# A mixture-of-experts block on one core: 16-bit pairs in the routing, fewer constant matmuls, the gates built later, and two output buffers

## The diff under test

The batches of constant matmuls shrink: 10, 10 and 10 in the last three steps of the attention pipeline become 5, 4 + 2 and 8; 22 after the ranks become 16; 26 ahead of slot 0 become 11. Slot and row numbers are kept as two equal f16 values side by side, so that the comparisons that make pick_a, pick_b and the products read and write f16 alone, two neighbours at a time. The computation of the gates (VectorE's probabilities, three products, TensorE's 16 matmuls, four small operations) stood ahead of layer 1 of slots 0 and 1; now VectorE's part stands in step 0, and TensorE's in step 1 behind layer 1 of slot 2 and ahead of layer 2 of slot 1. Layer 2's output has two banks and two row buffers, each with its own scatter semaphore (not shown), so that layer 2 of a slot waits for the output before the last. ScalarE's load of the square-root table moves behind two copies, and the rows of slot 2 are normalised between the two halves of slot 0's hidden values.

```diff
@@ -47,6 +47,7 @@
 AHEAD = 4
+WARM_TAIL = (5, 4, 8)
 PSC = 4096.0
@@ -188,18 +192,19 @@
-        slot_b = sb("slot_b", [P, TILES])
+        pair_a = sb("pair_a", [P, TILES, 2], F16)
+        pair_b = sb("pair_b", [P, TILES, 2], F16)
         pick_b = work_b[:, :].bitcast(F16).rearrange("p (t n) -> p t n", t=TILES)
-        picked = v_blk[:, :, :, :].rearrange("p b j n -> p (b j n)").bitcast(F16)[:, 0:TILES * 4 * SLOTS].rearrange(
-            "p (t n a) -> p t n a", t=TILES, n=4)
+        picked = v_blk[:, :, :, :].rearrange("p b j n -> p (b j n)").bitcast(F16)[:, 0:TILES * 4 * EVEN].rearrange(
+            "p (n t a) -> p n t a", t=TILES, n=4)
...
             "p (n s c t) -> p n s c t", n=2, s=2, c=DC)
-        p_parts = sb("p_parts", [P, 3, TILES], F16)
-        table = sb("table", [P, 3, SLOTS])
+        p_parts = sb("p_parts", [P, 3, TILES, 2], F16)
+        table = sb("table", [P, 3, EVEN])
@@ -623,6 +630,8 @@
                         ps_x[:, lo * D:hi * D], ACT.Copy).then_inc(copied_x, 1)
+                if i == TILES:
+                    load_sqrt()
                 if i == -1:
@@ -655,8 +664,6 @@
                     nc.scalar.activation(tanh_g[:, :], gates_sb[:, :], ACT.Tanh).then_inc(tanh_ready, 1)
-                if i == TILES:
-                    load_sqrt()
                 if i == TILES + 1:
@@ -698,10 +709,10 @@
                         hidden(0)
+                        deviation()
                     hidden(1)
-                if slot(a + 3):
-                    act.wait_ge(var3, a + 4)
-                    nc.scalar.activation(std3[:, :], std3[:, :], ACT.Sqrt).then_inc(std3_ready, 1)
+                if slot(a + 3) and not x_first:
+                    deviation()
@@ -928,22 +939,33 @@
                                                 ALU.mult, ALU.add))
-            link(route, nc.vector.tensor_scalar(slot_a[:, :], slot_a[:, :], MAGIC, MAGIC, ALU.add, ALU.subtract))
-            link(route, nc.vector.scalar_tensor_tensor(slot_b[:, :], slot_a[:, :], -float(P), pos[:, :],
+            def twice(v):
+                return v.unsqueeze(2).to_broadcast([P, TILES, 2])
+
+            def in_pairs(v, tiles, n):
+
+                return v.unsqueeze(2).to_broadcast([P, tiles, n // 2, 2])
+
+            link(route, nc.vector.tensor_scalar(pair_a[:, :, :], twice(slot_a[:, :]), MAGIC, MAGIC, ALU.add,
+                                                ALU.subtract))
+            link(route, nc.vector.scalar_tensor_tensor(pair_b[:, :, :], pair_a[:, :, :], -float(P), twice(pos[:, :]),
                                                        ALU.mult, ALU.add))
             link(route, nc.vector.tensor_tensor(
-                pick_a[:, :, :], slot_a[:, :].unsqueeze(2).to_broadcast([P, TILES, SLOTS]),
-                c32_sb[:, C_SLOT:C_SLOT + SLOTS].unsqueeze(1).to_broadcast([P, TILES, SLOTS]), ALU.is_equal))
+                pick_a.rearrange("p t (a i) -> p t a i", i=2), in_pairs(pair_a[:, :, :], TILES, EVEN),
+                c16_sb[:, H_SLOT:H_SLOT + EVEN].rearrange("p (a i) -> p a i", i=2).unsqueeze(1).to_broadcast(
+                    [P, TILES, EVEN // 2, 2]), ALU.is_equal))
             nc.vector.tensor_tensor(
-                picked[:, :, 0, :], pick_a[:, :, :],
-                c32_sb[:, C_VAL:C_VAL + TILES].unsqueeze(2).to_broadcast([P, TILES, SLOTS]), ALU.mult
-            ).then_inc(picks_ready, 1)
+                picked[:, 0, :, :].rearrange("p t (a i) -> p t a i", i=2),
+                pick_a.rearrange("p t (a i) -> p t a i", i=2),
+                in_pairs(c16_sb[:, H_VAL:H_VAL + 2 * TILES].rearrange("p (t i) -> p t i", i=2), TILES, EVEN),
+                ALU.mult).then_inc(picks_ready, 1)
             for t in range(0, TILES, TPB):
                 nc.vector.tensor_tensor(
-                    pick_b[:, t:t + TPB, :],
-                    c16_sb[:, H_IOTA:H_IOTA + P].unsqueeze(1).to_broadcast([P, TPB, P]),
-                    slot_b[:, t:t + TPB].unsqueeze(2).to_broadcast([P, TPB, P]), ALU.is_equal
+                    pick_b[:, t:t + TPB, :].rearrange("p t (n i) -> p t n i", i=2),
+                    c16_sb[:, H_IOTA:H_IOTA + P].rearrange("p (n i) -> p n i", i=2).unsqueeze(1).to_broadcast(
+                        [P, TPB, P // 2, 2]),
+                    in_pairs(pair_b[:, t:t + TPB, :], TPB, P), ALU.is_equal
                 ).then_inc(picks_ready, 1)
@@ -965,15 +987,30 @@
-            dve.wait_ge(lexp_ready, 1)
-            link(route, nc.vector.tensor_reduce(r_u[:, :], r_b[:, :, :], AX.X, ALU.add))
...
+            def gates_of_slots():
+
+                dve.wait_ge(lexp_ready, 1)
+                link(route, nc.vector.tensor_reduce(r_u[:, :], r_b[:, :, :], AX.X, ALU.add))
+                link(route, nc.vector.reciprocal(prob[:, :], r_u[:, :]))
+                link(route, nc.vector.tensor_copy(p_parts[:, 0, :, :], twice(prob[:, :])))
+                link(route, nc.vector.tensor_tensor(prob[:, :], prob[:, :], p_parts[:, 0, :, 0], ALU.subtract))
+                link(route, nc.vector.tensor_scalar(prob[:, :], prob[:, :], PSC, None, ALU.mult))
+                link(route, nc.vector.tensor_copy(p_parts[:, 1, :, :], twice(prob[:, :])))
+                link(route, nc.vector.tensor_tensor(p_parts[:, 2, :, :], twice(prob[:, :]), p_parts[:, 1, :, :],
+                                                    ALU.subtract))
+                for n in range(3):
+                    nc.vector.tensor_tensor(
+                        picked[:, 1 + n, :, :].rearrange("p t (a i) -> p t a i", i=2),
+                        pick_a.rearrange("p t (a i) -> p t a i", i=2),
+                        in_pairs(p_parts[:, n, :, :], TILES, EVEN), ALU.mult).then_inc(ppicks_ready, 1)
+                dve.wait_ge(ptable_made, 1)
+                link(route, nc.vector.tensor_copy(table[:, :, :], ps_gates))
+                link(route, nc.vector.tensor_tensor(table[:, 1, :], table[:, 1, :], table[:, 2, :], ALU.add))
+                link(route, nc.vector.scalar_tensor_tensor(table[:, 0, :], table[:, 1, :], 1.0 / PSC,
+                                                           table[:, 0, :], ALU.mult, ALU.add))
+                nc.vector.tensor_scalar(gate_p[:, :], table[:, 0, :], tanh_g[:, 1:2], 1.0 / (WSC * WSC),
+                                        ALU.mult, ALU.mult).then_inc(gate_p_ready, 1)
+                dve.wait_ge(gate_p_ready, 1)
@@ -992,9 +1029,25 @@
-                rows_late = isinstance(a, int) and a < 0
+                def normalise_slot():
+                    dve.wait_ge(std3_ready, a + 4)
+                    nc.vector.reciprocal(rstd3[:, :], std3[:, :]).then_inc(rs3, 1)
+                    dve.wait_ge(rs3, a + 4)
+                    if a + 3 > 0:
+                        dve.wait_ge(turned3, a + 3)
+                    nc.vector.tensor_scalar(xn[:, :], residual[:, a + 3, :], mv[:, 0:1], rstd3[:, :],
+                                            ALU.subtract, ALU.mult).then_inc(xn3_ready, 1)
+
+                def variance():
+                    nc.vector.bn_aggr(mv[:, :], stats[:, :]).then_inc(ag3, 1)
+                    dve.wait_ge(ag3, a + 4)
+                    nc.vector.tensor_scalar(std3[:, :], mv[:, 1:2], EPS, None, ALU.add).then_inc(var3, 1)
+
+                rows_late = a < -1
                 if slot(a + 3) and not rows_late:
                     slot_stats()
+                    if a == -1:
+                        variance()
                 if slot(a + 1) and a != -1:
@@ -1005,50 +1058,24 @@
                         low_of_hidden(0)
+                        normalise_slot()
                     low_of_hidden(1)
-                if slot(a + 3):
+                if slot(a + 3) and a != -1:
                     if rows_late:
                         slot_stats()
...
+                    variance()
+                    normalise_slot()
+                if a == 0:
+                    gates_of_slots()
                 if slot(a):
                     dve.wait_ge(y_made, a + 1)
-                    wait_past(dve, scattered, a * 16)
-                    nc.vector.scalar_tensor_tensor(y_rows[:, :], ps_y[:, 0:D], gate_p[:, bass.ds(a, 1)],
+                    wait_past(dve, scattered[odd], a // 2 * 16)
+                    nc.vector.scalar_tensor_tensor(y_rows[odd], ps_y[odd][:, 0:D], gate_p[:, bass.ds(a, 1)],
                                                    residual[:, a, :], ALU.mult, ALU.add
-            def before3(a):
-                if a == -1:
-
-                    for n in range(3):
-                        nc.vector.tensor_tensor(
-                            picked[:, :, 1 + n, :], pick_a[:, :, :],
-                            p_parts[:, n, :].unsqueeze(2).to_broadcast([P, TILES, SLOTS]), ALU.mult
-                        ).then_inc(ppicks_ready, 1)
...
-            pipeline3(step3, before3)
+            pipeline3(step3)
@@ -1124,6 +1151,8 @@
                     mm.then_inc(turned_x, 1)
+                if i == TILES:
+                    keep_warm(2, c16_sb[:, 0:C16_WARM])
```

(32 more changed lines are left out.)

## What the kernel has to compute

```python
x = x + tanh(g_xattn[0]) * xattn(layernorm(x), ctx, ctx, mask, WQ, bQ, WK, bK, WV, bV, WO, bO)
n = layernorm(x)                       # (2048, 256) as x_flat
probs = softmax(n @ w_gate + b_gate)   # 8 experts
route_p, route_idx = max(probs), argmax(probs)
h = relu(n @ W1[e] + b1[e])            # 256 -> 1024, for every expert e
y = h @ W2[e] + b2[e]                  # 1024 -> 256
x = x + tanh(g_ffn[0]) * y[route_idx] * route_p
```

## Baseline

| what | value |
|---|---|
| median of three runs | 309.12 us |
| the profiled execution's own time | 309.7 us |
| its span | 307.7 us |
| TensorE busy | 280.5 us (91%) |
| VectorE busy | 229.2 us (74%) |
| ScalarE busy | 187.6 us (61%) |
| GpSimd busy | 130.9 us (43%) |
| mean granted TensorE clock | 0.967 of full speed |
| chain that ended last | TensorE 67%, VectorE 17%, ScalarE 8% |

### Its profile

One profiled execution on the slowest core, in us unless ns is written; L12 is line 12 of the kernel. 1 busy time (PEld: TensorE's weight loads), 2 busy tenths in 40 slices (PEclk: granted clock), 3 DMA queues, 4 the chain that ended last, 5 costly groups with the idle time before them and its releaser, 6 DMA issues.

```text
span 307.7 us, 7978 instructions
## 1 busy us (share of the span) xinstructions
PE 280.5 (91%) x2810; PEld 243.7 (79%) x2810; DVE 229.2 (74%) x534; ACT 187.6 (61%) x447; POOL 130.9 (43%) x152
## 2 busy tenths in 40 slices
PE   6986988999999999998848899999999999999990
PEld 3665767888888988885425789999999999999980
DVE  4578576899999999876883877777776776777730
ACT  2267388889999999899201635645545556456420
POOL 3041153667767768789051023423324324233121
PEclk9998799999999999999778999999999999999997
DMA  6956134444553275810011011111111211111000
GB/s 171 322 195 221 44 113 154 156 153 156 170 170 141 66 240 175 283 34 17 3 38 47 2 36 36 38 54 28 55 46 36 60 39 46 34 39 53 15 2 0
DMA packets 20052, 28.38 MB, mean 92 GB/s; under 512 B 2717, under 2 KB 16671, under 8 KB 20016
## 3 DMA queue, kind: packets, MB, share of 16 engines
q1 hardware_dynamic: 16960, 21.97, 21.6%
q0 software_dynamic: 2240, 5.12, 5.8%
q10 hardware_dynamic: 816, 0.79, 0.8%
HBM read 23.67 MB, written 5.11 MB: 94 GB/s over the span
## 4 chain that ended last, share of the span: by engine, by line
PE 67%; DVE 17%; ACT 8%; issue 4%; DMA 1%; POOL 0%; SPq 0%; DVEq 0%; ACTq 0%
PE ps L1283 6%; PE ps L1310 6%; PE ps L1312 6%; PE ps L1284 6%; PE ps L1311 6%; PE ps L1286 6%; PE ps L1167 4%; PE ps L1139 4%; PE ps L1104 3%; PE ps L1059 3%; PE ps L1149 3%; PE ps L1133 2%; DVE row_max L805 2%; PE ps L1262 2%; DVE weights_even L797 1%
## 5 line engine op out<-in xcount | busy, mean ns | idle before, releaser
L543 POOL DMA_INDIRECT out<-weights_even,idx_out x23 | 23.3, 1015 | 92.7 <-DVE weights_even L1026 92.7
L687 ACT ACTIVATE w_qo<-ps,stage 128x128 f32<-128x128 f32 x184 | 52.3, 372 | 16.2 <-PE ps L1286 16.2
L1283 PE MATMUL ps<-xt_pair,weights_even 128*128 128x128 f16 x184 | 40.3, 219 | 1.3 <-DVE xt_pair L1002 1.2
L1284 PE MATMUL ps<-xt_pair,weights_even 128*128 128x128 f16 x184 | 40.3, 219 | 0.0
L1283 PE MATMUL ps<-xt_pair,weights_odd 128*128 128x128 f16 x184 | 40.3, 219 | 0.0
L1284 PE MATMUL ps<-xt_pair,weights_odd 128*128 128x128 f16 x184 | 40.3, 219 | 0.0
L1286 PE MATMUL ps<-xt_pair,weights_even 128*128 128x128 f16 x184 | 40.3, 219 | 0.0
L1286 PE MATMUL ps<-xt_pair,weights_odd 128*128 128x128 f16 x184 | 40.3, 219 | 0.0
L983 DVE CAST work_a<-w_qo 128x512 f16<-128x512 f32 x46 | 19.7, 427 | 24.4 <-DVE stats L991 14.8
L985 DVE TENSOR_TENSOR work_c<-w_qo,work_a 128x512 f16<-128x512 f32 x46 | 32.3, 703 | 1.6
L506 POOL TENSOR_TENSOR weights_even<-weights_odd,weights_even 128x256 f16<-128x256 f32 x32 | 22.5, 735 | 22.7 <-ACT weights_even L609 22.7
(11 more groups left out here) (188 smaller groups left out, 795.4 us busy)
## 6 DMA issues: line engine op xcount, KB each, us to landing
weights_odd<-w SPq DMA_DIRECT2D x16, 512.0 KB, 4.3
weights_even<-w SPq DMA_DIRECT2D x16, 512.0 KB, 3.9
x_rows<-x_now SPq DMA_DIRECT2D x16, 128.0 KB, 1.7
stage<-x SPq DMA_DIRECT2D x3, 512.0 KB, 9.1
stage<-x SPq DMA_DIRECT2D x2, 256.0 KB, 6.8
stage<-x_rows,idx_in POOLq DMA_INDIRECT x23, 3.0
out<-weights_even,idx_out POOLq DMA_INDIRECT x23, 2.5
work_a<-ctx ACTq DMA_DIRECT2D x1, 256.0 KB, 3.0
```

The costliest lines, as they stand in the source:

```text
L543: pool.indirect_dma_start(out, bass.IndirectOffsetOnAxis(ap=idx_out[:, a:a + 1], axis=0), y_rows[:, :], None, bounds_check=last_row, oob_i ...
L687: ins = nc.scalar.activation(h_full[:, cols], ps_h[1 - odd][:, cols], ACT.Relu, bias=b1_slots[:, f, bass.ds(a + 1, 1)])
L1283: pe.matmul(o, w_hi, x_hi[:, c, :], start=(c == 0), stop=False)
L1284: pe.matmul(o, w_hi, x_lo[:, c, :], start=False, stop=False)
```

## A guess before measuring

TensorE was taken to bound from slot 0 on, VectorE's routing and 26 constant matmuls before it. Gains 1.6 + 3.4 + 0.3 + 0.7 = 6.0 us gave 303.1; 0.9 charged for the clock made 304.0 (301.0 to 307.0).

## Measured

The kernel now needs 1.2% less time.

The changed kernel takes 304.45 us, the median of 20 runs (302.44 to 307.51); the kernel before takes 308.06 us over 20 runs (307.03 to 309.23). The ratio is 0.9877 with a 95% interval of 0.985 to 0.9905, so it is 1.2% faster. (The ratios leave out runs more than 1.5% above the fastest of the same kernel.) The profiled execution took 303.39 us where that of before took 309.7 us, so the two profiled executions differ by 6.3 us and the medians by 3.6 us. The spread of the runs explains part of that. The trace of before is of an execution longer than any of that kernel's 20 runs.

The account below looks back on a forecast made before the run.

Parts of the forecast that it names:

- Batch ahead of slot 0: Ahead of slot 0's turning: eleven constant matmuls in place of 26 end at about 162.4, gaining 3.4 us.
- the low clock that would then fall on layer 1 of slot 0: Part of layer 1 of slot 0 may run at 1.2 GHz after only 11 constant matmuls; 0.9 us charged.
- The picks in pairs of f16: VectorE's routing chain: f16 pairs double the rate of the comparisons, 3.6 us becoming about 2.0, a gain of 1.6 us.
- The gates: Their matmuls and VectorE's waits leave the front, but VectorE's chain and the same 0.68 us return in step 1: zero.
- The two banks: Last slot's layer 2: its 0.58 us wait for the row before goes, about 0.7 us with the drain.
- The tail's smaller batches and the moved table load: Attention tail and ScalarE's table load: together a gain of 0.3 us, an estimate.
- The forecast's way to no gain: Low clock lasts through layer 1 of slots 0 and 1, costing 5.4 us, and pairs bring nothing: 309.2 us.

## Looking back

### Why the prediction was nearly right in time, and where it was wrong

The forecast was 304.0 us (301.0 to 307.0), the measured median 304.45. That the two are so close is partly luck. The forecast started from 309.12, a median of three runs, and the kernel before is at 308.06 over 20, so its start was 1.1 us too high; and it foresaw a gain of 5.1 us where 3.6 came, so its gain was 1.5 us too large. The changed kernel's runs lie in two groups, the lower from 302.3 to 304.8 us and the upper, a third of them, from 306.5 to 307.5.

The main cause of the gain is the batch of constant matmuls ahead of slot 0: with 11 in place of 26 and nothing else changed, the kernel before went from 308.42 to 306.29 us (four runs; by the interval of the ratio the gain is 1.4 to 3.1 us), and with 26 put back into the changed kernel it went from 304.0 to 306.34. So it is worth 2.1 to 2.3 us. Slot 0's rows were ready 3.8 us before TensorE turned (transposed) them in the trace of before; after the change it is 0.2 us.

- **Batch ahead of slot 0, forecast 3.4 us, less 0.9 us for the low clock that would then fall on layer 1 of slot 0.** The mechanism is right in both parts: forecast 2.5 us net, measured 2.1. In the profile of the kernel before with 11, TensorE turned slot 0's rows 3.4 us sooner behind the index table, as forecast, but 34 of the 48 matmuls of layer 1 then ran at half clock, and with the turning this gave back 2.0 us. The low clock reached layer 1 of slot 0 in three of the five profiles with 11 and nothing in the gap; in the two of them that are of the changed kernel or a variant of it the stretch from that layer to layer 2 of slot 2 took 21.2 to 21.3 us in place of 20.0. So 0.9 us was too small for an execution in which it happens, and about right over all (an estimate: three of five profiles, at 1.2 to 2.0 us each). What the 26 cost differs by execution too: they took 7.07 us in the trace of before, which is of a long execution, and 5.75 us in a profile of the changed kernel with 26, where the clock rose sooner.
- **The gap ahead of slot 0 filled.** With 16 more constant matmuls in the gap in front of that batch, where TensorE waits, the clock stayed at 1.00 in the profile and the median was 302.33 us, against 304.0 for the changed kernel in the same set of runs. Four runs each, which overlap, do not show how much this is worth. That the filling keeps the clock up is likely, not shown: in one profile with the gap left open the clock stayed at 1.00 behind it as well.
- **The picks in pairs of f16, forecast 1.6 us.** The forecast took the doubled rate to turn 3.6 us into 2.0; half of 3.6 is 1.8. From the first comparison to the index table it took 3.88 us before (151.90 to 155.78) and 2.44 after (151.56 to 154.00): 1.44 us. This is read from the two traces; no run had the pairs alone. Operations of 512 elements went from 0.684 to 0.416 us, not to half, as a part of each does not depend on its length: before, 368 elements took 0.545 us and 512 took 0.684, so on a straight line (an estimate) about 0.19 us would remain at zero elements. The Trainium skill, VectorE: DVE Perf Modes, section "The TRN2 errata — SBUF-src ops pay a fixed extra latency per instruction", gives (N+151)/0.96 ns for an addition of two 32-bit tensors. By its figures an estimate for 512 elements is 691 ns, and for half as many cycles, 424; the trace has 684 and 416, so it agrees within 2%.
- **The gates, forecast zero.** The stretch from layer 1 of slot 0 to layer 2 of slot 2 lost 0.2 us. Layer 2 of slot 0 starts 2.1 us sooner behind its layer 1, as TensorE no longer has the products and two waits there (0.82 us for the next rows, 0.41 for the gates). But the products now wait 0.90 us for VectorE and TensorE waits 0.89 more ahead of layer 1 of slot 3, and by slot 2 all is given back. A wait moved into a stretch that TensorE bounds has to be paid there.
- **The two banks, forecast 0.7 us.** The last slot's layer 2 follows the one before after 2.73 us in place of 3.48, so 0.75. In between they bring nothing: from layer 2 of slot 2 to layer 2 of the last slot but one it took 106.91 us before and 106.90 after.
- **The tail's smaller batches and the moved table load, forecast 0.3 us: the term with the wrong sign.** From the first batch of the tail to the one-hot matrix the three profiles of the kernel before and its variants took 15.36 to 15.37 us. The changed kernel took 15.73 us, and so did its variants, within 0.01 us, but for two. With all batches as before (and two matmuls more in the middle one) it took 16.33 us, and in the profile from the upper group 17.39. So the smaller batches did save 0.6 us within the changed kernel, but the rest of the change cost 1.0 there. Of this, 0.4 us are one VectorE operation between the experts' scores and the one-hot matrix: of the same form in both kernels, it took 0.27 us in those three profiles and 0.67 in all six of the changed kernel and its variants, where it overlaps a GpSimd operation that was over ahead of it before. Whether that overlap is the reason was not tried.
- **The upper group, for which the forecast had no term.** In the one profile of it the clock was at half right behind the smaller first batch, from about 133.2 to 136.6 us, and the index table came 1.7 us later; another 1.8 us came at and behind slot 0's batch. With 10 in the first batch alone the changed kernel took 303.46 us (six runs, on the chip where the kernel before took 308.42) and none lay above 304.2, where the changed kernel had 8 of 24 above 306.4. Together with seven runs with all batches as before this points to the first batch, but it is not proof. The same batch of 5 in the kernel before changed nothing (307.82 against 308.42 us, ratio 0.9972 to 1.0026), so it needs something else of the change, and what that is stays open.

The forecast's way to no gain is also mis-added: 303.1 + 1.6 + 5.4 is 310.1 us, not 309.2.

What the terms add to, roughly: 2.1 for the batch with its low clock, 1.4 for the picks and 0.75 for the banks, less 0.4 for the tail and 0.2 for the gates, is 3.7 us, against 3.6 measured. So close a sum is partly chance: the first term is uncertain by 0.9 us either way, the others come from one trace of each kernel, and the upper group, which lifts the mean by about 1 us, is in none of them.

### What to carry to other kernels

Where constant matmuls hold an engine back from work that is ready, taking them out can pay less than the wait that it removes, as they also absorb the low clock that real matmuls then run in: here 3.4 us sooner at the start of the work became 1.5 us at its end in one execution. To put them where the engine waits anyway (the gap behind the index table) is worth a trial; here it gave the lowest median, on four runs. Compare the spread of the runs as well as two traces: one trace of each kernel showed 6 us here and the medians 3.6. A place ahead of the first changed instruction shows how much of a gain between two traces is only spread: 0.7 us here. A computation moved from the front into a stretch that an engine fills entirely gains only if its inputs are ready by then.

### What the hardware showed that was not expected

- The low clock does not come at the same place in each execution of one kernel. In one execution of the changed kernel it was at half from about 157.7 to 161.1 us, in another from 157.1 to 167.4 and also from 133.2 to 136.6; both had it at half from about 147 to 151 as well. TensorE's idle time ahead of the fall at 157.7 was 2.95 us; around the one at 133.2 it was idle for only 0.63 us, behind five constant matmuls, and in the other execution the same 0.63 us brought no fall. The Trainium skill, TensorE: Matmul & The Clock Gate, section "What's actually happening", states that the number of matmuls at the low clock varies from run to run of the same kernel; these profiles agree: the same 11 constant matmuls took 3.15 us in one execution and 3.68 us in the other.
- With the same gap of 2.95 us in front (TensorE idle until 157.54), the profile of the changed kernel with the old batch sizes in the tail showed the clock at 1.00 from 157 to 162 us and falling only at about 162.6, 0.4 us into layer 1 of slot 0, after TensorE's waits for slot 0's rows (0.90 us) and their turned copy (1.15 us).
